# Attention on one core: narrow products of two steps issued together, PSUM banks split four and two between maxima tiles and score tiles

### What does this kernel compute?

```python
def _L0_xattn_ref(q, k, v, w_q, b_q, w_k, b_k, w_v, b_v, w_o, b_o):   # B=4, S=1024, 16 heads of 32
    qh, kh, vh = proj(q, w_q, b_q), proj(k, w_k, b_k), proj(v, w_v, b_v)
    scores = jnp.einsum('bhsd,bhtd->bhst', qh, kh) / np.sqrt(D_K)
    attn = jax.nn.softmax(scores, axis=-1)
    out = jnp.einsum('bhst,bhtd->bhsd', attn, vh)
    return out.transpose(0, 2, 1, 3).reshape(B, S, N_HEADS * D_K) @ w_o.T + b_o

x = x + jnp.tanh(g_xattn[0]) * _L0_xattn_ref(_layernorm(x), ctx_1024, ctx_1024, ...)
x = x + jnp.tanh(g_ffn[0]) * _L0_ffn_ref(_layernorm(x), ...)           # 512 -> 2048 -> 512
```

### Which lines change?

The loop issues the narrow products only after every even step: `weigh_ones` for a pair of steps and then `weigh_v` for the two steps before. The sixteen wide matmuls of two steps so stand in one stretch. The maxima tiles rotate over four PSUM banks from the 45th tile on (three before that), the score tiles over two. In an even step the last score is issued before the last maxima tile. The maxima run 12 tiles ahead in place of 8, with four more tiles issued inside the projection. VectorE transposes and inverts the denominators after the reductions of one step and spreads the inverse two steps later. SyncE issues the rows of the maxima before the store of a half's output.

```diff
--- before.py
+++ after.py
@@ -88,21 +88,26 @@
 PAIRS = BSTEPS // 2
 MTILES = GH * QT * SB
 PER = MTILES // KT
-AHEAD = 2 * PER
+AHEAD = 3 * PER
 BTILES = MTILES * HALVES
 PS = 4
 ONES_LAG = 4
+SPREAD_AT = KT + 2
 QK_LOADS = 3 * (SB + 1)
-RING = 3
-SCORES = GH * KT
-
-
-def back(i):
-
-
-    return RING if i >= RING else i + 1 + (SCORES - 1 - i) % RING
-
-
+EARLY = MTILES + AHEAD
+EARLY_BANKS = 3
+TILE_BANKS = 4
+SCORE_BANKS = 2
+
+
+def tile_bank(m):
+
+    return m % EARLY_BANKS if m < EARLY else (m - EARLY) % TILE_BANKS
+
+
+def last_in_bank(m):
+
+    return next((e for e in range(m - 1, -1, -1) if tile_bank(e) == tile_bank(m)), None)
 
 
 def place(h):
@@ -127,7 +132,7 @@
         self.m_sum = m.sb("m_sum", [P, GH * QT, 2], F32R)
         self.m_parts = m.sb("m_parts", [P, 2, GH * QT], F32R)
         self.m_rows = m.sb("m_rows", [P, 2 * GH * QT])
-        self.sm_ps = [m.ps(f"sm{i}") for i in range(RING)]
+        self.sm_ps = [m.ps(f"sm{i}") for i in range(EARLY_BANKS)]
 
         self.qk_in = [m.sem(f"qk_in{g}") for g in range(GROUPS)]
         self.v_in_sem = [m.sem(f"v_in{g}") for g in range(GROUPS)]
@@ -194,16 +199,17 @@
         st, th = divmod(r, SB)
         if i == 0 and half == 0:
             pe.wait_ge(self.qk_in[g], QK_LOADS * DMA * (b + 1 + h // HALVES))
-        if not (isinstance(b, int) and BTILES * b + n < RING):
-            pe.wait_ge(self.sm_read, BTILES * b + n - back(i) + 1)
-        nc.tensor.matmul(self.sm_ps[i % RING][:], self.qs[g][0:STACK, half, j, st * P:(st + 1) * P],
+        earlier = last_in_bank(BTILES * b + n)
+        if earlier is not None:
+            pe.wait_ge(self.sm_read, earlier + 1)
+        nc.tensor.matmul(self.sm_ps[tile_bank(BTILES * b + n)][:], self.qs[g][0:STACK, half, j, st * P:(st + 1) * P],
                          self.ks[g][0:STACK, j, th * NT:(th + 1) * NT], start=True, stop=True).then_inc(self.sm_done, 1)
 
     def maxima(self, dve, b, n):
         nc = self.nc
         h, i = divmod(n, MTILES)
         dve.wait_ge(self.sm_done, BTILES * b + n + 1)
-        nc.vector.tensor_reduce(self.mx2[h % 2][:, i // SB, i % SB:i % SB + 1], self.sm_ps[i % RING][:],
+        nc.vector.tensor_reduce(self.mx2[h % 2][:, i // SB, i % SB:i % SB + 1], self.sm_ps[tile_bank(BTILES * b + n)][:],
                                 AX_X, ALU.max).then_inc(self.sm_read, 1)
         if i == MTILES - 1:
             dve.wait_ge(self.sm_read, BTILES * b + n + 1)
@@ -231,8 +237,8 @@
 PBANKS = 3
 
 
-MAX_AFTER = {PNCH - 3: (2, 2, 2, 2, 1, 1, 1, 1, 0, 1, 0, 1),
-             PNCH - 2: (2, 2, 2, 2, 1, 1, 1, 1, 0, 1, 0, 1),
+MAX_AFTER = {PNCH - 3: (2, 2, 2, 2, 1, 1, 1, 1, 1, 1, 1, 1),
+             PNCH - 2: (2, 2, 2, 2, 1, 1, 1, 1, 1, 1, 1, 1),
              PNCH - 1: (1, 1, 1, 1, 1, 1, 1, 1, 1, 1, 1, 1)}
 
 
@@ -589,7 +595,8 @@
         den = [m.sb(f"den{i}", [P, NT]) for i in range(2)]
         inv = m.sb("inv", [P, NT // DH, 1])
         o_fin = [m.sb(f"o_fin{i}", [P, NT]) for i in range(2)]
-        st_ps = [m.ps(f"st{i}") for i in range(RING)]
+        st_ps = [m.ps(f"st{i}") for i in range(SCORE_BANKS)]
+        lead.sm_ps.append(m.ps("sm3"))
         o_ps = m.ps("o")
         den_ps = m.ps("den")
 
@@ -630,9 +637,9 @@
 
             def batch(b, more):
                 for h in range(2, HALVES + 2):
-                    store(b, h - 2)
                     if exists(b, h + 1, HALVES):
                         lead.put_rows(sp, b, h + 1)
+                    store(b, h - 2)
                     if more and h % 2:
 
                         g = (h - 2) // SB
@@ -702,7 +709,7 @@
 
                         act.wait_ge(pv_done, BSTEPS * b + s + 1)
                         act.wait_ge(sum_done, PAIRS * b + s // 2 + 1)
-                    nc.scalar.activation(probs[:, s % PS, j], st_ps[(GH * s + j) % SCORES % RING][:], ACT.Exp,
+                    nc.scalar.activation(probs[:, s % PS, j], st_ps[j % SCORE_BANKS][:], ACT.Exp,
                                          scale=SCALE).then_inc(exp_done, 1)
 
             def read_numerator(b, h):
@@ -739,18 +746,18 @@
                 nc.vector.transpose(den[h % 2][:].rearrange("p (c w) -> p c w", w=DH),
                                     inv[:].broadcast_to([P, NT // DH, DH])).then_inc(inv_done, 1)
 
-            DIVIDE = {(0, 0): spread, (0, 2): invert, (1, 2): gather}
-
             BEFORE = KT + ONES_LAG
             def step(b, s):
-                for k in range(PER):
-                    if s >= BEFORE and ((s - BEFORE) % KT, k) in DIVIDE:
-                        DIVIDE[(s - BEFORE) % KT, k](b, (s - BEFORE) // KT)
-                    n = MTILES + AHEAD + PER * s + k
+                for n in range(MTILES + AHEAD + PER * s, MTILES + AHEAD + PER * (s + 1)):
                     if exists(b, n, BTILES):
                         lead.maxima(dve, b, n)
                         if n % MTILES == MTILES - 1:
                             lead.turn_maxima(dve, b, n // MTILES)
+                if s >= SPREAD_AT and s % KT == SPREAD_AT % KT and exists(b, (s - SPREAD_AT) // KT, HALVES):
+                    spread(b, (s - SPREAD_AT) // KT)
+                    invert(b, (s - SPREAD_AT) // KT)
+                if s >= BEFORE and s % KT == BEFORE % KT:
+                    gather(b, (s - BEFORE) // KT)
 
             for s in range(BEFORE):
                 step(0, s)
@@ -764,17 +771,14 @@
 
                 h, kt = divmod(s, KT)
                 g, half = place(h)
-                i = GH * kt + j
                 first = isinstance(b, int) and b == 0
                 if first and s < BSTEPS and s % (SB * KT) == 0 and j == 0:
                     pe.wait_ge(rows_set, 2 + g)
-                if first and s == 0 and j == 2:
-                    pe.wait_ge(pj_free, over - 2)
-                if i == 0:
+                if kt == 0 and j == 0:
                     pe.wait_ge(rows_in, P // DH * DMA * (HALVES * b + h + 1))
-                if not (first and GH * s + j < RING):
-                    pe.wait_ge(exp_done, GH * (BSTEPS * b + s) + j - back(i) + 1)
-                nc.tensor.matmul(st_ps[i % RING][:], ks[g][0:MROWS, j, kt * P:(kt + 1) * P],
+                if not (first and GH * s + j < SCORE_BANKS):
+                    pe.wait_ge(exp_done, GH * (BSTEPS * b + s) + j - SCORE_BANKS + 1)
+                nc.tensor.matmul(st_ps[j % SCORE_BANKS][:], ks[g][0:MROWS, j, kt * P:(kt + 1) * P],
                                  qs[g][0:MROWS, half, j], start=True, stop=True).then_inc(st_done, 1)
 
             def weigh_v(b, s):
@@ -815,14 +819,22 @@
                 tiles = [n for n in range(MTILES + AHEAD + PER * s, MTILES + AHEAD + PER * (s + 1))
                          if exists(b, n, BTILES)]
                 for j in range(GH):
+                    last = j == GH - 1 and s % 2 == 0
+                    if last and exists(b, s, BSTEPS):
+                        scores(b, s, j)
                     for n in tiles[j:j + 1]:
+                        if n == EARLY + EARLY_BANKS and isinstance(b, int) and b == 0:
+                            pe.wait_ge(pj_free, over - 2)
                         lead.scores_for_max(pe, b, n)
-                    if exists(b, s, BSTEPS):
+                    if not last and exists(b, s, BSTEPS):
                         scores(b, s, j)
-                if s >= 1 and exists(b, s - 1, BSTEPS):
-                    weigh_v(b, s - 1)
-                if s >= ONES_LAG and s % 2:
+                if s % 2:
+                    return
+                if s >= ONES_LAG:
                     weigh_ones(b, (s - ONES_LAG) // 2)
+                for v in (s - 2, s - 1):
+                    if v >= 0 and exists(b, v, BSTEPS):
+                        weigh_v(b, v)
 
             for s in range(ONES_LAG):
                 step(0, s)
```

### What did one profiled run look like?

The page is one execution under the profiler, slowest core; times in us unless marked ns, Lnnn a source line. Parts: engine busy times, 40 slices in busy tenths (PEclk is TensorE's granted clock), DMA queues, the critical chain, the costliest instruction groups (busy, mean ns, idle before and its releaser), DMA issues. The chain is left out here.

```text
span 1975.8 us, 27371 instructions
## 1 busy us (share of the span) xinstructions
PE 1896.7 (96%) x9546; PEld 1241.2 (63%) x9546; DVE 1473.2 (75%) x2499; ACT 1073.0 (54%) x1878; POOL 976.7 (49%) x405
## 2 busy tenths in 40 slices
PE   7999999999999999999999996885999999999997
PEld 5888885444444444444444443664888888888886
DVE  6455667777777777777777753895878888988976
ACT  3222225666665666666666663554655656656554
POOL 1000005777677767776777674893333333333332
PEclk9999999999999999999999998997999999999999
DMA  7658559143322333333222004994020210110110
GB/s 261 221 213 256 191 165 237 22 87 81 79 61 58 72 82 87 86 86 81 65 58 62 7 12 160 335 333 135 0 65 1 64 61 4 64 50 14 64 43 23
DMA packets 120013, 200.00 MB, mean 101 GB/s; under 512 B 10960, under 2 KB 43728, under 8 KB 119888
## 3 DMA queue, kind: packets, MB, share of 16 engines
q1 hardware_dynamic: 119888, 198.48, 34.7%
HBM read 122.43 MB, written 75.50 MB: 100 GB/s over the span
## 5 line engine op out<-in xcount | busy, mean ns | idle before, releaser
L206 DVE TENSOR_REDUCE att_mx<-att_sm 128x1 f32<-128x512 f32 x1024 | 638.9, 680 | 153.3 <-PE att_sm L199 153.0
L669 POOL TENSOR_TENSOR att_psum<-att_probs 128x2048 f32<-128x2048 f32 x127 | 583.5, 4594 | 301.1 <-PE att_den L810 251.0
L705 ACT ACTIVATE att_probs<-att_st 128x512 f32<-128x512 f32 x1024 | 529.8, 602 | 332.1 <-PE att_st L777 330.6
L199 PE MATMUL att_sm<-att_ks,att_qs 96*128 96x512 f32 x1024 | 432.9, 424 | 1.0 <-DVE att_mx L206 1.0
L1361 POOL TENSOR_TENSOR ffn_a<-ffn_a,ffn_v 128x512 f32<-128x512 f32 x128 | 219.3, 1714 | 386.5 <-DVE ffn_v L1382 386.5
L777 PE MATMUL att_st<-att_qs,att_ks 98*128 98x512 f32 x1024 | 403.8, 397 | 3.4 <-ACT att_probs L705 2.3
L199 PEld LDWEIGHTS att_sm<-att_ks,att_qs 96*128 96x128 f32 x1024 | 193.0, 188 | 249.1 <-DVE att_mx L206 182.2
L791 PE MATMUL att_o<-att_probs,att_vg 128*32 128x512 f32 x2048 | 272.7, 604 | 0.0
L777 PEld LDWEIGHTS att_st<-att_qs,att_ks 98*128 98x128 f32 x1024 | 193.8, 190 | 47.4 <-ACT att_probs L705 13.4
L1304 ACT ACTIVATE ffn_g<-ffn_v,ffn_lower_bias 128x512 f32<-128x512 f32 x128 | 92.8, 725 | 235.3 <-DVE ffn_v L1382 235.3
L1515 PE MATMUL ffn_h<-ffn_x_hi,wf_hi 128*128 128x512 f32 x512 | 205.2, 401 | 4.8 <-DVE ffn_x_lo L1436 4.8
(11 more groups left out here) (136 smaller groups left out, 2627.7 us busy)
## 6 DMA issues: line engine op xcount, KB each, us to landing
att_qs<-q_hi SPq DMA_DIRECT2D x64, 256.0 KB, 9.2
att_ks<-k_hi SPq DMA_DIRECT2D x32, 512.0 KB, 9.4
prj_ct<-in_ctxT SPq DMA_DIRECT2D x8, 1024.0 KB, 9.3
prj_xt<-in_x SPq DMA_DIRECT2D x8, 1024.0 KB, 11.8
k_hi<-prj_kh SPq DMA_DIRECT2D x8, 1024.0 KB, 4.7
k_lo<-prj_kl SPq DMA_DIRECT2D x8, 1024.0 KB, 6.9
v<-prj_vt SPq DMA_DIRECT2D x8, 1024.0 KB, 4.4
att_qs<-q_lo SPq DMA_DIRECT2D x32, 256.0 KB, 7.8
```

The source lines that it names most:

```text
L199: nc.tensor.matmul(self.sm_ps[i % RING][:], self.qs[g][0:STACK, half, j, st * P:(st + 1) * P], self.ks[g][0:STACK, j, th * NT:(th + 1) * N ...
L206: nc.vector.tensor_reduce(self.mx2[h % 2][:, i // SB, i % SB:i % SB + 1], self.sm_ps[i % RING][:], AX_X, ALU.max).then_inc(self.sm_read, 1)
L669: nc.gpsimd.tensor_tensor(psum[q % 2][:], probs[:, slot], probs[:, slot + 1], ALU.add).then_inc(sum_done, 1)
L705: nc.scalar.activation(probs[:, s % PS, j], st_ps[(GH * s + j) % SCORES % RING][:], ACT.Exp, scale=SCALE).then_inc(exp_done, 1)
```

### What were the times without the change?

| what | value |
|---|---|
| median of 3 runs | 1976.88 us (1976.73 to 1977.05) |
| profiled execution, its own time | 1977.63 us |
| its span | 1975.8 us |
| granted TensorE clock, mean | 0.986 of full speed |
| PE busy | 1896.7 us (96%) |
| DVE busy | 1473.2 us (75%) |
| ACT busy | 1073.0 us (54%) |
| POOL busy | 976.7 us (49%) |
| exponentials, L705 on ACT | 1024, mean 602 ns |
| reductions of maxima tiles, L206 on DVE | 1024, mean 680 ns |
| first and last matmul into a score tile | start at 305.7 and 1195.7 us |

### What happened to the run time?

Change in run time: +4.6%.

| | before | after |
|---|---|---|
| median | 1976.97 us (1976.73 to 1981.04, 4 runs) | 2066.82 us (2066.65 to 2072.59, 4 runs) |
| ratio | | 1.0457, 95% interval 1.0444 to 1.0469 |
| span of the profiled execution | 1975.8 us | 2065.2 us |
| granted TensorE clock, mean | 0.986 | 0.986 |

The kernel became slower by 4.6%, some 90 us.

A forecast was written before the change was run, and what follows sets the result against it. TensorE was taken to bound attention; waits for two score banks outweigh the saved turn, adding 0.4 to 0.7 us to each of about 127 pairs, 50 to 90 us in all: 2053 us predicted, range 2012 to 2078.

The forecast's parts named there:

- The four maxima tiles that moved into the projection: In the projection, the four tiles that attention loses were forecast to change the time by nothing.
- TensorE bounds the stretch: In attention, two steps were taken as 6.99 us in which TensorE never stops for long, at full clock.
- Turnover of a score bank: In attention, one score bank turns over in 1.08 to 1.19 us, so two banks give scores every 0.54 to 0.60.
- Wide part: In a pair's merged stretch of wide matmuls, narrow products were forecast to begin 4.6 to 4.95 us in.
- A pair, 7.4 to 7.7 us, and the total: In attention, a pair lasts 0.4 to 0.7 us more than before, times about 127 pairs: 50 to 90 us.
- The saved turn: Between wide and narrow matmuls, one turn fewer per pair gives back about 0.3 us, alone 38 us.
- The other side: In attention, two score banks sustain the 0.47 pitch, only the saved turn remains: 1939 us; chance of faster 0.09.
- Four maxima banks: In attention, four banks for the maxima keep VectorE (4 x 0.62 us a step) off the path, where it was not.
- The end without maxima tiles: In attention's last steps, where only scores are left, a pair goes from 6.2 us to about 7.2.

### Why was the prediction right, and which of its steps missed?

The main cause, shown by the runs: with two PSUM banks for score tiles in place of three, TensorE waits for ScalarE's exponentials. The change took 2066.8 us where the kernel before took 1977.0 (ratio 1.0457). The same change with only the banks put back to three and three took 1975.5 us (ratio 0.9987), and the bank split alone, with the narrow products left after every step, took 2045.4 (ratio 1.0336). With the change kept whole but each exponential taking half the columns (387 ns in place of 595), 81 of the 90 us went: 1985.5 us. The other parts of the change (the pairing, the maxima 12 tiles ahead, VectorE's order, the rows issued first) cost nothing on balance, since the kernel that keeps them all and has the banks of before is as fast as before; they were not tried one by one. The four maxima tiles that moved into the projection were put at nothing; the first score tile came 1.0 us later with them (306.7 us from the start against 305.7).

- **TensorE bounds the stretch.** The prediction took two steps as 6.99 us of TensorE without long stops. That held for the kernel before: no score tile waited for ScalarE there until the last ten steps, where only scores are left. It is also why each new wait of TensorE came out in the time, though ScalarE, which it waited for, was busy only some 60% of the stretch: what holds TensorE is how long one bank takes to come back, not how full ScalarE is.

- **Turnover of a score bank, 1.08 to 1.19 us.** It was summed from three pieces of the old trace: 0.65 us from the start of an exponential to the next matmul in its bank, found in the few steps at the end where only scores are issued, and 0.43 or 0.54 from that matmul to its own exponential (0.43 after a warm matmul, whose weights were loaded ahead, 0.54 after a cold one, which starts together with its weight load). After the change the third, fifth and seventh score of one stretch, all in the same bank, started at 710.30, 711.49 and 712.68 us, 1.19 apart both times; in the stretch before it at 702.58, 703.86 and 705.02, 1.28 and 1.16 apart. (The 1.28 belongs to the first score of a new half of queries; its weight load waited for nothing that the profile names, so it is not all turnover.)

```profile
710.30 0.50 PE L781 MATMUL att_st<-att_qs,att_ks 98*128 98x512 f32 x1
...
711.49 0.50 PE L781 MATMUL att_st<-att_qs,att_ks 98*128 98x512 f32 x1
...
712.68 0.99 PE L781 MATMUL att_st<-att_qs,att_ks 98*128 98x512 f32 x2
```

  So, over one turn of the two banks, a score came every 0.58 to 0.64 us, mostly 0.595, which is the upper edge of the forecast 0.54 to 0.60, and the old pitch of 0.47 was out of reach.

- **Wide part.** Narrow products were forecast to begin 4.6 to 4.95 us into the stretch and began at 5.01 (706.17 less 701.16) in the pair from 701.16 us, and at 4.96 (713.84 less 708.88) in the next; the first of these has the late score of a new half in it. The upper edge came out because of the piece that was taken as a range: the third, fifth and seventh score of a stretch, whose bank sets the pace, were cold ones. Their weight load ended its wait only when the matmul could start (both at 710.30), and the matmul lasted 0.50 us; before the change the weight load of a score ran about 0.23 us ahead of its matmul, which lasted 0.40. The fourth and sixth score waited too, but their weight load came some 0.08 us ahead and they lasted 0.41 (703.07 and 703.15). The mean of a score matmul rose from 397 to 453 ns.

- **A pair, 7.4 to 7.7 us, and the total.** Measured 7.72 in the pair from 701.16 us and 7.68 in the mean. So the upper end of the range was the truth, and the total of 2066.8 us lies 14 us over the 2053 that was given as likeliest, inside the range of 2012 to 2078. The term that was sized too low is this one: the likeliest time went by about 0.6 us a pair, between warm and cold matmuls, where the cold case, 0.7 us times 127 pairs on top of 1977, gives 2066. That this comes so close is in part luck: the pairs with both kinds of tiles lost some 80 us and the last eleven steps some 10, of which 3.3 are a lower clock that no term foresaw.

- **The saved turn, 0.3 us a pair.** Sized a little too high, and split the wrong way: 0.2 us had been given to the wide matmuls and 0.1 to the narrow ones. In the paired kernel with three and three banks and VectorE's reductions halved (so that nobody held the maxima tiles), a pair took 6.75 us (704.10 to 710.85), 0.24 less than the 6.99 before: the wide part took 4.04 us where it had taken 4.14, the narrow part 2.71 where it had taken 2.85. The Trainium skill, in "TensorEngine Tiling (Array Packing)", section "Key Properties", says that changing the tiling mode drains TensorE; the trace agrees and puts the turn at about 0.1 us on the way in: after the change the first narrow matmul starts 0.33 us after the last wide one (705.84 to 706.17), against a pitch of 0.234; on the way back the first wide matmul lasts 0.50 us, not 0.40.

- **The other side.** The prediction named as the way to a faster kernel that two banks sustain the pitch of 0.47. They did not, not even with exponentials of half the columns: these took 387 ns in place of 595, a pair came to 7.03 us, and the kernel took 1985.5.

- **Four maxima banks are not needed before, and are once the steps are paired.** The prediction said that VectorE was not on the path. That is nearly so for the kernel before: most of its pairs took 6.98 us, and every fourth 7.05 or 7.09, in which a maxima tile's weight load waited 0.24 us for a reduction (at 517.34, for one) and the matmul after it started 0.08 us late (0.31 us behind it, at a pitch of 0.234). But in the paired kernel with three maxima banks the sixth and seventh maxima tile of a stretch came at VectorE's pitch of 0.60 us, and the pair took 6.95 us instead of the mean of 6.82 with the reductions halved. In the paired kernel each split of the six banks holds up one of the two kinds of tiles, and eight banks do not hold four and three beside numerator and denominator.

- **The end without maxima tiles.** It was forecast at 7.2 us a pair, after 6.2. The pairs at full clock took that: 7.25, 7.19 and 7.19 us (from 1255.01, 1271.23 and 1278.42), where the kernel before took 6.07 to 6.17. But the granted clock fell there, which was not foreseen, and the pairs from 1246.25 and 1262.26 us took 8.76 and 8.97. Rows of the kernel after, in windows of 8 us and then in its two stretches at the lower clock: window, its length, busy time (and count) of PE, PEld, DVE, ACT and POOL, then the granted clock, DMA share and GB/s.

```profile
1236.00:1244.00 8.00, 8.00 (x46) 3.26 (x46) 6.28 (x11) 4.68 (x9) 4.89 (x2) 1.00 0.01 2
1244.00:1252.00 8.00, 7.15 (x40) 2.35 (x36) 1.65 (x7) 4.47 (x9) 6.38 (x3) 0.89 0.10 35
1252.00:1260.00 8.00, 7.00 (x37) 2.12 (x32) 0.00 (x0) 4.09 (x8) 3.77 (x2) 0.90 0.00 0
...
1268.00:1276.00 8.00, 7.16 (x32) 2.22 (x28) 1.68 (x3) 3.95 (x8) 3.66 (x2) 0.83 0.01 2
```

```profile
1250.20:1253.60 3.40, 3.40 (x17) 0.90 (x19) 0.00 (x0) 1.24 (x3) 3.40 (x1) 0.50 0.00 0
...
1267.30:1270.70 3.40, 3.40 (x24) 0.81 (x16) 1.68 (x3) 0.23 (x1) 2.54 (x1) 0.50 0.02 5
```

And the narrow products of one such pair, at the lower clock:

```profile
1266.82 1.52 PE L814 MATMUL att_den<-att_psum,att_ones 128*32 128x512 f32 x8
...
1268.09 3.21 PE L795 MATMUL att_o<-att_probs,att_vg 128*32 128x512 f32 x16
...
1271.23 0.73 PE L781 MATMUL att_st<-att_qs,att_ks 98*128 98x512 f32 x2
```

  They took 4.41 us (1266.82 to 1271.23) in place of 2.71. The last eleven steps cost some 10 us more than before, of which the two pairs at the lower clock are 3.3 (8.76 and 8.97 less 7.19 each).

### What carries over to other kernels?

Before taking a bank from a ring, sum one bank's turnover from rows (matmul start to reader start, reader's length, reader's end to the next matmul in the bank, taken from a stretch where that wait already shows) and divide it by the banks: if that is above the pitch at which the producer issues, the producer slows to it, however idle the reader is on average. Longer runs of matmuls between other work make it worse, as they give the slower reader less time to catch up; what a merged stretch saves at its ends is small (0.24 us here against 0.7 lost). In this kernel two banks turned over in 1.19 us gave a score every 0.595 us, against a pitch of 0.47; with three banks the scores waited 5.4 us in all. Where a wait is likely, count the matmul behind it as one whose weights are not loaded: here that was so for the scores whose bank set the pace.

### What did the runs show of the hardware that was not expected?

- Halving an exponential's columns from 512 to 256 took its time from 595 to 387 ns, and halving a reduction's (out of PSUM as well) took it from 682 to 424 ns. If the time grows evenly with the columns, 170 to 180 ns of both are fixed (2 x 387 - 595 = 179; 2 x 424 - 682 = 166), an estimate from two sizes each.
- TensorE's granted clock stayed at 1.00 from 400 us to the last maxima tile in every kernel, though in the kernel after 674 weight loads waited for a bank between 300 us and that tile. It fell near the end, where no maxima tiles fill the gaps, in all four kernels that issue the narrow products of two steps together (the kernel after; with three and three banks; with halved exponentials; with three and three banks and halved reductions): it stood at 0.50, which is 1.2 GHz, for 3.4 us at a time, once or twice before the last score, so some window of 8 us there had 0.79 to 0.90. Before it fell, TensorE had issued narrow products and then the scores of a pair, with short waits for exponentials between them (0.19 to 0.54 us in the kernel after). With the narrow products after every step the clock stayed at 1.00 to the last score, with two score banks too, where such waits stood in every step. What tells the two apart is open. The Trainium skill, in "TensorE: Matmul & The Clock Gate", section "A second HAM failure mode: psum-queue depth-cycling", tells of a kernel whose cycling through PSUM banks left small idle spells between groups of matmuls and made the clock go up and down between its two levels, 1.2 and 2.4 GHz. The end of the paired kernels looks like that; the body, with more such waits, does not.
